# Adding the gate row to a mask in place, by accumulating transfers, in a graph attention layer

**Profiler page.** One profiled execution on the slowest core, in us unless ns is written; L12 is line 12 of the kernel. 1 busy time (PEld: TensorE's weight loads), 2 busy tenths in 40 slices (PEclk: granted clock), 3 DMA queues, 4 the chain that ended last, 5 costly groups with the idle time before them and its releaser, 6 DMA issues.

```text
span 236.0 us, 4563 instructions; the slowest of 8 cores (231.9 to 236.0 us)
## 1 busy us (share of the span) xinstructions
PE 213.7 (91%) x1734; PEld 122.4 (52%) x1734; DVE 184.3 (78%) x328; ACT 143.5 (61%) x207; POOL 22.3 (9%) x57
## 2 busy tenths in 40 slices
PE   0679999977998899999989899999989999999993
PEld 0379933433444455555545455555545555555551
DVE  0798669399999995999999876999999199853005
ACT  2398894658877954957795790957956146543000
POOL 1478920000000000000000000000000000000000
PEclk9999999999999999999999999999999999999999
DMA  5883999999840513022000002020000022000004
GB/s 132 289 291 58 136 161 173 165 174 168 139 81 4 89 17 75 0 92 90 3 1 0 3 0 87 5 89 3 1 3 1 3 89 89 3 0 3 0 0 178
DMA packets 6955, 17.07 MB, mean 72 GB/s; under 512 B 788, under 2 KB 788, under 8 KB 6934
## 3 DMA queue, kind: packets, MB, share of 16 engines
q0 software_dynamic: 2304, 8.39, 21.8%
q1 hardware_dynamic: 4480, 8.39, 10.4%
q10 hardware_dynamic: 150, 0.01, 0.0%
HBM read 20.98 MB, written 4.19 MB: 107 GB/s over the span
## 4 chain that ended last, share of the span: by engine, by line
PE 47%; DVE 30%; issue 10%; ACT 6%; DMA 3%; DVEq 1%; POOL 1%; SPq 0%; ACTq 0%; POOLq 0%
PE acc L795 10%; PE acc L793 10%; PE acc L794 10%; DVE prob_lo L628 8%; DVE score L614 5%; PE acc L842 5%; DVE gated L600 4%; PE acc L855 4%; DVE best L546 3%; DMA x_sb<-in_x 3%; ACT open_d L366 2%; DVE x_sb L652 2%; DVE dot_junk L506 2%; PE acc L833 2%; ACT prob L404 1%
## 5 line engine op out<-in xcount | busy, mean ns | idle before, releaser
L793 PE MATMUL acc<-h_hi,prob_hi 128*128 128x460 f16 x256 | 91.3, 357 | 1.2 <-DVE prob_lo L621 1.2
L795 PE MATMUL acc<-h_hi,prob_lo 128*128 128x460 f16 x256 | 91.4, 357 | 0.0
L794 PE MATMUL acc<-h_lo,prob_hi 128*128 128x460 f16 x256 | 91.4, 357 | 0.0
L404 ACT ACTIVATE prob<-score,dots 128x512 f32<-128x512 f32 x64 | 44.0, 719 | 41.0 <-DVE score L614 40.7
L614 DVE SCALAR_TENSOR_TENSOR score<-s_row,d_steep,gated 128x512 f32<-128x512 f32 x64 | 45.3, 749 | 1.5 <-DVE gated L593 0.2
L628 DVE SCALAR_TENSOR_TENSOR prob_lo<-prob,prob_hi 128x1024 f16<-128x1024 f32 x31 | 37.8, 1220 | 7.2 <-ACT prob_hi L419 7.2
L419 ACT ACTIVATE prob_hi<-prob 128x1024 f16<-128x1024 f32 x31 | 32.8, 1057 | 13.2 <-PE acc L795 11.1
L795 PEld LDWEIGHTS acc<-h_hi,prob_lo 128*128 128x128 f16 x256 | 24.8, 97 | 24.9
L793 PEld LDWEIGHTS acc<-h_hi,prob_hi 128*128 128x128 f16 x256 | 24.7, 97 | 20.3 <-DVE prob_lo L621 1.7
L794 PEld LDWEIGHTS acc<-h_lo,prob_hi 128*128 128x128 f16 x256 | 24.8, 97 | 18.6
L806 PE MATMUL acc_rest<-h_hi,prob_hi 128*128 128x53 f16 x256 | 26.6, 186 | 4.1 <-DVE prob_lo L628 4.1
(11 more groups left out here) (72 smaller groups left out, 201.1 us busy)
## 6 DMA issues: line engine op xcount, KB each, us to landing
mask<-in_adj POOLq DMA_DIRECT2D x16, 512.0 KB, 12.7
x_sb<-in_x SPq DMA_DIRECT2D x8, 512.0 KB, 10.0
out<-x_sb SPq DMA_DIRECT2D x16, 256.0 KB, 2.1
score<-in_w_dst ACTq DMA_DIRECT2D x1, 2.0 KB
score<-in_w_src ACTq DMA_DIRECT2D x1, 2.0 KB
score<-in_b ACTq DMA_DIRECT2D x1, 0.0 KB
w_sb<-in_w ACTq DMA_DIRECT2D x1, 4.0 KB, 8.5
```

Source lines behind the costliest of these rows:

```text
L404: nc.scalar.activation(prob[:, q % 2, half, :], score[:, q % 2, half, :], ACT.Exp, bias=dots[:, j, 0:1]).then_inc(prob_ready, 1)
L793: nc.tensor.matmul(out_main, p_hi, hi[:, 0:MAIN], start=start, stop=False)
L794: nc.tensor.matmul(out_main, p_hi, lo[:, 0:MAIN], start=False, stop=False)
L795: last = nc.tensor.matmul(out_main, p_lo, hi[:, 0:MAIN], start=False, stop=stop)
```

**Starting point.**

- three runs: 237.54, 239.26, 241.25 us (median 239.26)
- profiled execution: 238.12 us, of which the slowest core's span 236.0 us
- the eight cores' spans: 231.9 to 236.0 us, granted clock 0.989 to 1.000
- PE busy: 213.7 us, 91%
- VectorE (DVE) busy: 184.3 us, 78%
- ScalarE (ACT) busy: 143.5 us, 61%
- GpSimd (POOL) busy: 22.3 us, 9%

**Task.**

```python
# x: (8, 2048, 512) f32, adj: (8, 2048, 2048) int32, about 0.4% ones and the diagonal
h = maximum(layernorm(x), 0)
s_src, s_dst = einsum('bnh,h->bn', h, w_src), einsum('bnh,h->bn', h, w_dst)
scores = leaky_relu(s_src[:, :, None] + s_dst[:, None, :] + b, 0.2)
scores = where(adj + eye == 0, -inf, scores)
out = x + einsum('bij,bjh->bih', softmax(scores, axis=-1), h)
```

**Patch.** The gate row is added by VectorE only for tiles 0 to 3 of each block. For tiles 4 to 15 GpSimd issues three transfers for each block, of four tiles each, which read the gate row from SBUF (repeated for every tile and partition) and add it to the mask where it stands. The score of those tiles reads the mask itself and waits for the group's transfer. GpSimd issues the loads of blocks 0, 1 and 2, then the additions for block 0, then the loads of block 3, then the other additions. The loads of block 3 wait for scores of block 0 where they waited for its closed tiles.

```diff
+        gate_added = [[sem(f"gate_added{b}_{g}") for g in range(G)] for b in range(Q)]
...
             def load_adj(b, g):
                 if b >= SLOTS:
-                    pool.wait_ge(gated_ready, T * (b - SLOTS) + GROUP * (g + 1))
+                    pool.wait_ge(score_ready, T * (b - SLOTS) + GROUP * (g + 1))
...
+            def add_gate(b, g):
+                pool.wait_ge(gate_row_ready, b + 1)
+                pool.dma_start(masks(b)[:, GROUP * g:GROUP * (g + 1), :],
+                               gate_row[:, b % 2, :, :].broadcast_to([P, GROUP, C]), accum_op=ALU.add) \
+                    .then_inc(gate_added[b][g], 16)
...
-            for b in range(1, Q):
+            for b in range(1, SLOTS):
                 for g in range(G):
                     load_adj(b, g)
+            for b in range(Q):
+                for g in range(1, G):
+                    add_gate(b, g)
+                if b + SLOTS < Q:
+                    for g in range(G):
+                        load_adj(b + SLOTS, g)
...
             def take_gate_row(b):
                 act.wait_ge(gate_spread, b + 1)
                 if b >= 2:
-                    act.wait_ge(gated_ready, T * (b - 1))
+                    act.wait_ge(gated_ready, GROUP * (b - 1))
+                    for g in range(1, G):
+                        act.wait_ge(gate_added[b - 2][g], 16)
...
-                dve.wait_ge(gated_ready, u + 1 if u < 2 else 2 * (q + 1))
+                if j < GROUP:
+                    dve.wait_ge(gated_ready, u + 1 if u < 2 else GROUP * b + (j | 1) + 1)
+                    closed = gated[:, q % 2, half, :]
+                else:
+                    dve.wait_ge(gate_added[b][j // GROUP], 16)
+                    closed = masks(b)[:, j, :]
...
                 nc.vector.scalar_tensor_tensor(score[:, q % 2, half, :], s_row[:, b % 2, :], d_steep[:, j:j + 1],
-                                               gated[:, q % 2, half, :], ALU.max, ALU.add).then_inc(score_ready, 1)
+                                               closed, ALU.max, ALU.add).then_inc(score_ready, 1)
...
                 if q + AHEAD < PAIRS:
-                    close_pair(q + AHEAD)
+                    if (q + AHEAD) % K < GROUP // 2:
+                        close_pair(q + AHEAD)
                     score_unit(2 * (q + AHEAD))
```

**Effect.** Change in run time: +2.3%.

| | before | after |
|---|---|---|
| median | 238.81 us (4 runs, 237.54 to 241.25) | 243.81 us (4 runs, 243.48 to 244.09) |
| ratio | | 1.0227, 95% interval 1.0178 to 1.0276 |
| profiled execution, span | 238.12 us, 236.0 us | 244.09 us, 242.3 us |
| mean of the eight cores' spans | 233.4 us | 239.9 us |
| DVE busy | 184.3 us | 168.3 us |

What follows compares the result with a forecast made beforehand. TensorE was taken to set the time from 78 us, VectorE before that in block 0. 239.3 + 13 (wait for additions) + 2 (clock) - 3 (relief of VectorE) gave about 252 us, range 245 to 264.

Steps and rivals of the forecast that it cites:

- the sign: Whole kernel: slower by over 2% at 0.86, within 2% at 0.09, faster by over 2% at 0.05.
- the stall: Block 0, TensorE: nothing to do from 57 us on, pair 1 starting at about 72.5 us, not 59.55.
- What the new wait is, and what stands behind it: Block 0: additions queue behind mask loads, so pair 2's score starts some 13 us late, with pair 1's low part behind it.
- The busy stretch up to 68 us: DMA engines, block 0: full with loads of blocks 1 and 2; one block 3 load moves behind, backlog ends near 65 us.
- The clock: TensorE after block 0's long idle stretch: some granted clock may be lost, say 2 us.
- Later additions land in time: Later blocks: first addition wanted some 10 us after the gate row, queue nearly empty, so additions should land in time.
- What the relief of VectorE is worth: 24 additions, 16.4 us, leave VectorE: about 2 us gained in block 0, perhaps 1 us more from later gaps.
- 2.7 us a unit: TensorE from 77.94 to about 230 us: 56 units (tiles of a block) take 2.7 us each, setting the time.

**Why the prediction had the sign and the stall right, and the size wrong.**

The forecast was 252 us in a range of 245 to 264, as 239.3 + 13 (wait) + 2 (clock) - 3 (relief of VectorE). The kernel took 243.81 us against 238.81 before. The main cause of the slowdown is the wait in block 0: its three additions stand in GpSimd's DMA queue behind the loads of masks for blocks 1 and 2, issued earlier and partly still to run, so that the first lands 20.3 us after issue and VectorE waits 12.8 us for it on the slowest core. With the four loads of block 2 issued after the additions, and nothing else changed, it landed after 6.2 us and the kernel took 232.01 us.

- **What the new wait is, and what stands behind it: right in kind, and in size by luck.** The score of pair 2 was said to start 13 us late; VectorE waited 12.8 us for the first addition on the slowest core. By the stretch from the first low part of block 0 to that of pair 1, less the 6.25 us that this takes where nothing stalls, the eight cores waited 10.5 to 13.0 us, 11.4 on average. The first addition had been expected at 69 to 71 us and landed at 66.5 us. The busy stretch up to 68 us was read as loads of blocks 1 and 2 with one load of block 3; in the trace before, the last load of block 2 landed at 62.3 us and two loads of block 3 followed, at 64.7 and 68.3 us. After the change the last load of block 2 landed at 63.8 us, not near 65, and the first addition 2.7 us behind it, not 4 to 6. But the forecast was also read from a core that began block 0 late: it took the score of pair 2 to be wanted at 56.9 us, and on the slowest core after it was wanted at 53.7 us. The landing came 3.5 us sooner and the need 3.2 us sooner, and the two cancel. The Trainium skill, "DMA: Bandwidth & Descriptors", section "Two DMAs through the same engine are not ordered", says that within one queue of one DMA engine descriptors start in order; the trace agrees as far as landings show it: the last load issued ahead landed at 63.8 us, the first addition at 66.5, the third at 72.0, and a load issued after them at 74.4.
- **The clock: right, and near in size.** 2 us were forecast. The granted clock was 0.50, which is 1.2 GHz, for 5.9 us after the idle stretch, and 2.4 GHz after that. With TensorE kept busy through the wait the clock stayed at 1.00, block 0 was 2.1 us shorter on average over the cores, and the kernel took 240.54 us, 3.3 us less, of which about 2 us are the clock's. The Trainium skill, "TensorE: Matmul & The Clock Gate", section "Part 1: The HAM clock gate (the "warmup" mystery)", gives the idle array the half rate and the busy one the full rate; the trace agrees with 0.50 and 1.00.
- **Later additions land in time: right.** With additions in blocks 1 to 3 alone, no score waited for one, and those blocks took 127.2 us, as with none at all.
- **What the relief of VectorE is worth: the step that failed.** It was put at about 2 us in block 0 and 1 us later, because TensorE was taken to need 2.7 us a unit from 78 us on, "with gaps of a microsecond or so". It is worth 6.5 us. With the additions left out altogether, so that VectorE had the relief and no transfer stood in the way, block 0 took 45.5 us and not 48.4, and blocks 1 to 3 took 127.2 us and not 130.8: 2.9 + 3.6 = 6.5 us, and the kernel 231.02 us. The 2.7 us a unit was a mean that had the gaps in it: the 48 units of blocks 1 to 3 took 2.73 us each before and 2.65 after. The gaps stood in the trace before, as waits of TensorE for VectorE's small operations where the next block's rows are made (1.1 us for `s_lo`, 1.0 and 0.8 us for the gate), and after the change none of these 2.9 us was left; the remaining 0.7 us of the 3.6 was not traced to a line. In block 0 the waits of TensorE for the low parts of pairs were 4.1 us before and 1.4 with the additions left out, which is 2.7 of the 2.9 us.

With measured terms the change comes to 11.4 + 2 - 6.5, or about +7 us for the mean core, and the mean span rose by 6.5 us, from 233.4 to 239.9. The medians moved by 5.0 us. So of the 8.2 us between 252 and 243.81, the relief makes 3.5, the wait (11.4 and not 13 on average) 1.6, and the median before (239.3, where four runs gave 238.81) with the rounding up to 252 makes 1.2; the relief is the largest term, and alone it would have left the forecast inside its range. The last 1.9 us lie between that sum, which holds for the mean core, and the medians, which go by the slowest. The slowest core stood 2.7 us above the mean of its run on average before (seven runs) and 1.9 us in the changed kernel (four runs), but also 1.9 us with the loads of block 2 behind the additions, where there was no wait; so the wait isn't shown to be what evens the cores out, and this part stays open.

**What to carry to other kernels.**

Don't issue a transfer that something waits for behind prefetches on the same queue: here moving four loads behind it turned +5 us into -6.3 us, and the additions of the later blocks cost no time (blocks 1 to 3 took 127.2 us with nine of them and without any). Before moving work from an engine to DMA, look up what is still queued when the first such transfer is issued and when each of those transfers lands, not only how long the new one takes; the row of DMA busy shares doesn't tell whose transfers it shows. And a bound taken as time per unit from a long stretch hides the gaps in it: list the waits of the bounding engine in that stretch, small ones too, since they are what relief of the feeding engine gives back.

**What the runs showed that was not expected.**

- An accumulating transfer of 512 KB from SBUF to SBUF keeps the queue about as long as a mask load, some 3 us. The three issued from 103.0 to 104.5 us landed after 6.0 to 10.8 us; if the shortest is the first one's, that is 109.0 to 115.3 us, or 3.1 us apart.
- They cost GpSimd more: the issue of one took 1.8 us (median), that of a load 0.6 us. Its busy time rose from 22.3 to 38.6 us, at no cost that these runs show.
- Reading the mask in place of `gated` leaves the score as fast: 745 ns against 749 ns before.
- The stretch from the end of block 0 to the end of the last block took 127.2 us on the slowest core of all five kernels in which VectorE doesn't add the gate row to tiles 4 to 15 of the later blocks. Such a stage of a profile told these changes apart better than the medians, whose runs of the kernel before alone span 3.7 us.
